# Layer 2's sums of twelve target windows begun in layer 1, a memset behind each gather, three buffers of own products

## The chip, the cores and the metric

The kernel runs on one core of a Trainium2 chip. The metric is the time of one execution on the device in microseconds (us). TensorE is called PE here, VectorE DVE, ScalarE ACT, GpSimd POOL and SyncE SP.

## The reference

Two graph layers over 3125 nodes of 256 features, with 53125 edges sorted by target. The first is an attention over the edges into each node, followed by a dense step; the second adds up the rows of the sources of a node's edges and feeds the sum to a gated unit (GRU).

```python
h = relu(layernorm(x))
# layer 1: 4 heads of 16
ZU = einsum('nd,kdr->knr', h, U); logits = (ZU[:, src] * ZU[:, dst]).sum(-1) / 4
alpha = softmax of logits over the edges of each target
agg = segment_sum(alpha[..., None] * ZU[:, src], dst)
Z_half = 0.5 * h + 0.5 * einsum('k,knr,kdr->nd', softmax(head_w), agg, U)
DZ = Z_half @ Dmat.T
x = x + relu(Z_half + 0.1 * ((Z_half - DZ @ Dmat) @ Dmat) - 0.05)
# layer 2
h = relu(layernorm(x))
red = segment_sum(h[src] + relvectors[edge_type], dst)
x = x + gru_cell(red, h, w_ih, w_hh, b_ih, b_hh)
```

## The kernel before

The nodes are cut into 25 windows of 125 targets. Each engine has its own instruction stream, written out by hand, and the streams meet at semaphores; nothing but this order and the waits decides when something runs.

**Layer 1** goes through the windows one by one in `attend(t)`, which every engine has in its own form. For window t, POOL gathers the rows of the sources of all edges, 18 gathers of 128 rows (`source_rows`, L749), into one of three buffers; it may be three windows ahead, since it waits for DVE's weighted rows of window t - 3 (`V_made`). PE makes the target rows of the next window from target one-hots (`target_rows`, L1912) and the edge sums of this one (`sum_rows`, L2013). ACT makes the target one-hots two windows ahead (`target_one_hots`, L1626 and L1628, into one buffer `ohT`, so they wait until PE has used the ones before, `zd_made`). DVE multiplies rows into logits in three pieces (`logits`, L1061), compares numbers into one-hots (`pairs_of`, L1022), divides by the sums (`weigh`, L1215) and renews x. `normalise_rows` on ACT takes the logarithm and exponential of the variance (L1697, L1699), DVE makes a shift of one column out of it (`shift`, L1248), and ACT writes the rows of layer 2 (`h2s`).

Beside this, layer 1 prepares layer 2. For a window, the count matrix says how often each of the 25 blocks of 125 sources stands in the sum of each target: `count_ahead` on PE (L2073) multiplies pair one-hots of DVE, ACT keeps the counts (`keep_staged`, L1681), SP stores them (`store_counts`). `AHEAD` (22) windows have their counts made so. The products of a window's own rows with the recurrent weights (`own_products`) are made and stored as well.

**Layer 2** is `gru(t)`. PE adds 25 products of a count block with the source rows of a block (`sum_blocks`, L2115 and L2116; a row is held as three bf16 parts, `thirds`), DVE folds the halves, PE transposes them and makes the gates (L2145), DVE and ACT do the rest. PE makes the sum of the window ahead while DVE and ACT finish the one before. POOL loads the counts of a window (`load_counts`, L768) when the sum two windows before it is done; SP loads the own products two windows ahead. For the windows behind `AHEAD`, DVE builds the pair one-hots (`pair_part`, L1029) in `gru(t)` for window t + 3, and PE makes their counts within `sum_blocks` of the window before.

Of the kernel before, what the change touches and what calls it, by code (L numbers as in the profile page):

```python
# [24 lines left out]
def gnn_kernel(nc, x, edges, U, Dmat, head_w, rel, w_ih, w_hh, b_ih, b_hh, out):  # L25
# [30 lines left out]
    with ctx:  # L56
# [8 lines left out]
        own_table = nc.dram_tensor("own_table", [N, 3 * D], fp32, kind="Internal").ap()  # L65
# [114 lines left out]
        hTw_own = sb("hTw_own", [128, CH * W])  # L180
# [8 lines left out]
        hTw = hTw_own[:, :]  # L189
# [41 lines left out]
        AHEAD = 22  # L231
# [4 lines left out]
        LATER, MOVED = 7, 16  # L236
# [5 lines left out]
        staged = [narrow(setup[0:W, staged_at:3536]), cnt_rows[0:W, :].bitcast(bf16)[:, N:2 * N]]  # L242
        any_most = sb("any_most", [W, NW, K])
# [13 lines left out]
        tmp = sb("tmp", [W, D])  # L257
        h2s = sb("h2s", [W, 2, D])
        h2T_own = sb("h2T_own", [128, CH * W])
        own_out = sb("own_out", [W, 3 * D])  # L260
        own_in = part(W, 3 * SPAN, 2 * 3 * D).rearrange("p (h d) -> p h d", h=2)
# [26 lines left out]
        st_own = sem("st_own")  # L288
        l_own = [sem(f"l_own{h}") for h in range(2)]
# [119 lines left out]
        l_first = cntT_kept  # L409
        any_in = zu3_made  # L410
# [84 lines left out]

        def own_third(t):
            return ps(6, W, D, 2 * D) if t == NW - 3 else ps(2, W, 0, D)
# [13 lines left out]
        def _(sp):  # L511
# [64 lines left out]
            def prefetch(t, h):  # L576
                load_window_behind(t, h)
                if t <= AHEAD + 1:
                    store_counts(t - 2)
                store_own(t - 2)  # L580
                store_h2(t - 1, 1 - h)

            def store_counts(t):
                sp.wait_ge(staged_kept, GROUPS_OF_FIVES * (t + 1))
                for lo, hi in SIXTEENTHS:
                    sp.dma_start(counts_table[t * W + lo:t * W + hi, :], staged[t >= LATER][lo:hi, :]
                                 ).then_inc(st_counts, 16)

            def store_own(t):
                sp.wait_ge(own_kept, 2 * t + 2)  # L590
                sp.dma_start(own_table[t * W:(t + 1) * W, :], own_out[:, :]).then_inc(st_own, 16)

            def load_first_counts():
                sp.wait_ge(oht_made, NW - 1)
                sp.wait_ge(st_counts, 32 * (AHEAD - 1))
# [39 lines left out]
            def windowed():  # L635
# [18 lines left out]
                store_counts(AHEAD - 1)  # L654
# [9 lines left out]
                load_own(0, 0)  # L664
                load_own(1, 1)
# [4 lines left out]
                for t in range(NW):  # L670
                    out_window(t, t % 2)
                    if t + 2 < NW:
                        load_own(t + 2, t % 2)
                        load_h2(t + 2, t % 2)
                sp.wait_ge(st_out, 16 * NW)

            def load_own(t, h):
                sp.wait_ge(st_own, 16 * min(t + 2, NW))
                sp.dma_start(own_in[:, h, :], own_table[t * W:(t + 1) * W, :]).then_inc(l_own[h], 16)
# [37 lines left out]
        def _(pool):  # L717
# [23 lines left out]
            def source_rows(t, i, h):  # L741
# [5 lines left out]
                for c, (a, b) in enumerate(CHUNKS):  # L747
                    for j in range(a, b):
# [3 lines left out]
                        ).then_inc(g_zs[t % 3][c], 16)  # L752

            def windowed():
# [3 lines left out]
                pool.wait_ge(st_counts, 32 * AHEAD)  # L758
# [82 lines left out]
        def _(dve):  # L841
# [306 lines left out]
            def attend_next_to_last(t, h):  # L1148
# [8 lines left out]
                weigh(t, ps(5, W, 0, SUMS))  # L1157
# [13 lines left out]
            def attend_last(t, h):  # L1171
# [4 lines left out]
                weigh(t, ps(5, W, 0, SUMS))  # L1176
# [3 lines left out]
            def attend(t, i, h):  # L1180
# [14 lines left out]
                weigh(t, ps(5, W, 0, SUMS))  # L1195
# [55 lines left out]
            def gru(t, i, h):  # L1251
# [4 lines left out]
                nc.vector.tensor_copy(redS[:, :], ps(bank, W, D, 2 * D)).then_inc(sum_kept, 1)  # L1256
                dve.wait_ge(sum_kept, 2 * t + 1)
                nc.vector.tensor_tensor(redS[:, :], redS[:, :], ps(bank, W, 0, D), ALU.add).then_inc(sum_kept, 1)
                ahead = AHEAD <= t + 3 < NW
# [6 lines left out]
                dve.wait_ge(l_own[h], 16 * (i + 1))  # L1266
                nc.vector.tensor_tensor(rz[:, h, :], ps((4, 2)[h], W, 0, 2 * D), own_in[:, h, 0:2 * D], ALU.add).then_inc(rz_sum, 1)  # L1267
# [3 lines left out]
                nc.vector.tensor_tensor(nn[:, :], rz[:, h, 0:D], own_in[:, h, 2 * D:3 * D], ALU.mult).then_inc(nn_pre, 1)  # L1271
# [173 lines left out]
        def _(act):  # L1445
# [95 lines left out]
            def attend_next_to_last(t, h):  # L1541
                exponentials(t)
                for g in range(EARLIER, GROUPS_OF_FIVES):
                    keep_staged(t - 2, g)
# [37 lines left out]
            def attend(t, i, h):  # L1582
# [6 lines left out]
                cuts(t + 1, 1 - h)  # L1589
                if t >= 2:  # L1590
# [11 lines left out]
                if counts:  # L1602
                    keep_staged(t - 1, 2)
                keep_turned(t + 1)
                if counts:
                    for g in range(3, EARLIER):
                        keep_staged(t - 1, g)

# [55 lines left out]
            def first_of_rows(t):  # L1664

                if t == 1:
                    act.wait_ge(l_bias, 96)
                nc.scalar.activation(thirds(t)[:, 0, :], flat(xs[:, :, :], t, D), ACT.Relu, bias=rsw[:, 2:3],
# [6 lines left out]
            def keep_staged(t, g):  # L1675

                a, b = fives(g)
                if t and g == 0:
                    act.wait_ge(st_counts, 32 * t)
                act.wait_ge(counts_ahead, GROUPS_OF_FIVES * t + g + 1)  # L1680
                nc.scalar.activation(staged[t >= LATER].rearrange("p (a g d) -> p g a d", a=NW, g=BW)[:, a:b, :, :],  # L1681
# [109 lines left out]
        def _(pe):  # L1791
# [147 lines left out]
            def attend(t, h):  # L1939
                pe.wait_ge(x1_made, 2 * t - 1)  # L1940
                dense_part(t)
                target_rows(t + 1)
                sum_rows(t, h)
                turn_own(t - 1)
# [15 lines left out]
                turn_row(t + 1)  # L1960
                if counts:
                    count_ahead(t - 1, 4)
# [320 lines left out]
```

## Time and profile before

| | |
|---|---|
| runs | 1009.51, 1013.38, 1013.95 us; median 1013.38 |
| profiled execution | 1000.73 us, its span 998.9 us |
| mean granted clock of PE | 0.834 of full speed |
| busy | PE 877.0, PE weight loads 698.3, DVE 636.0, ACT 416.0, POOL 486.4 us |

Busy is the time in which an engine ran compute instructions; for POOL the gathers count. Setup ends and layer 1 begins some 80 us into the span, layer 2 near 710 us. A "mean granted clock" is PE's clock over a stretch as a share of full speed: 1.00 is 2.4 GHz, 0.50 is 1.2 GHz.

### The profile page before, as it was taken

To read this page: it belongs to the slowest core of one execution; us is meant where nothing else is said; L and a number is where in the kernel's file an instruction comes from. 1 tells how busy PE (TensorE), PEld (TensorE's weight loads), DVE (VectorE), ACT (ScalarE), POOL (GpSimd) and SP (SyncE) were. 2 spreads that over 40 slices of the span, in tenths; PEclk is the share of its full clock that TensorE was granted. 3 is DMA by queue.
4 is the path that set the end of the run, shared out by engine and by line. 5 is a ranking of instruction groups with operands and counts; after the bars stand their busy time and mean duration, and the time that the engine had idled before them with its cause. 6 is when DMAs were issued, how large, how long until landed. Compare 5 with 4: busy or idle time off the path is not lost.

```text
span 998.9 us, 13880 instructions
## 1 busy us (share of the span) xinstructions
PE 877.0 (88%) x4828; PEld 698.3 (70%) x4828; DVE 636.0 (64%) x1329; ACT 416.0 (42%) x812; POOL 486.4 (49%) x525
## 2 busy tenths in 40 slices
PE   6957798959898897979979888889899999999995
PEld 5846577738688686868868777776567766677773
DVE  5353878756967969797797988954233333333853
ACT  5522455535655656564564655732211111111241
POOL 4577777777776677767667677600000010000000
PEclk9955668675956959696696987969999999999999
DMA  9365144345564464555545555541344344443211
GB/s 198 74 134 160 50 99 112 89 134 131 138 155 118 114 149 119 148 118 140 126 116 139 141 153 125 142 129 39 110 129 124 117 129 135 126 124 116 88 49 37
DMA packets 55894, 119.22 MB, mean 119 GB/s; under 512 B 15686, under 2 KB 33219, under 8 KB 52694
## 3 DMA queue, kind: packets, MB, share of 16 engines
q1 hardware_dynamic: 35402, 85.29, 26.0%
q0 software_dynamic: 19360, 32.91, 19.2%
q8 instruction: 41, 0.67, 0.3%
q10 hardware_dynamic: 1056, 0.07, 0.1%
q14 instruction: 35, 0.28, 0.1%
HBM read 84.12 MB, written 33.99 MB: 118 GB/s over the span
## 4 chain that ended last, share of the span: by engine, by line
PE 57%; DVE 25%; DMA 6%; issue 5%; SPq 4%; ACT 3%; DVEq 0%; ACTq 0%
PE bank L2116 13%; PE bank L2013 10%; PE bank L1912 10%; DVE setup L1022 7%; PE bank L2115 6%; PE bank L2145 5%; DVE zus L1022 3%; DMA shared<-in_edges 3%; PE bank L2051 3%; PE bank L2146 2%; DMA h_table<-h2s 2%; SPq L478 2%; SPq L480 1%; DVE layer L1061 1%; DVE layer L1106 1%
## 5 line engine op out<-in xcount | busy, mean ns | idle before, releaser
L749 POOL DMA_INDIRECT shared<-zu_table,src_col x306 | 299.4, 978 | 111.3 <-issue 91.4
L749 POOL DMA_INDIRECT zs_third<-zu_table,src_col x144 | 141.5, 983 | 47.4 <-issue 43.3
L1912 PEld LDWEIGHTS bank<-zus,shared 125*128 125x128 f32 x900 | 156.0, 271 | 10.4 <-issue 6.7
L1912 PE MATMUL bank<-zus,shared 125*128 125x64 f32 x900 | 155.6, 356 | 3.4 <-ACT cnt_rows L1681 1.9
L2013 PE MATMUL bank<-layer,oh 128*125 128x84 f32 x900 | 150.8, 348 | 0.4 <-DVE layer L1106 0.4
L2013 PEld LDWEIGHTS bank<-layer,oh 128*125 128x125 f32 x900 | 147.9, 263 | 0.8 <-issue 0.8
L1022 DVE TENSOR_TENSOR setup<-iota_b,bank 128x500 bf16<-128x500 bf16 (+1 forms) x224 | 124.4, 608 | 5.4 <-PE bank L2073 5.2
L1267 DVE TENSOR_TENSOR layer<-bank,shared 125x512 f32<-125x512 f32 x25 | 17.3, 692 | 122.0 <-PE bank L2146 110.0
L768 POOL DMA_DIRECT2D shared<-counts_table x22 | 11.6, 530 | 164.0 <-PE bank L2116 128.6
L1626 ACT ACTIVATE shared<-shared,node_id 125x2304 f32<-125x2304 int32 x25 | 55.2, 2209 | 52.1 <-DMA shared<-in_edges 37.0
L2073 PE MATMUL bank<-setup 128*125 128x125 bf16 x400 | 45.5, 250 | 34.2 <-DVE setup L1022 33.7
L2116 PE MATMUL bank<-wide,shared 125*125 125x512 bf16 x208 | 71.6, 382 | 0.0
L2073 PEld LDWEIGHTS bank<-setup 128*125 128x125 bf16 x400 | 40.3, 161 | 44.6 <-DVE setup L1022 39.1
L1681 ACT ACTIVATE cnt_rows<-bank 125x500 bf16<-125x500 f32 (+1 forms) x105 | 64.9, 681 | 3.7 <-PE bank L2073 2.8
L2116 PE MATMUL bank<-wide,zus 125*125 125x512 bf16 x192 | 65.1, 379 | 0.0
L1712 ACT ACTIVATE layer<-layer 125x512 f32<-125x512 f32 x25 | 15.8, 631 | 115.3 <-DVE layer L1267 115.3
L1010 DVE SCALAR_TENSOR_TENSOR oh<-iota_w,win_first,bank 128x2250 f32<-128x2250 f32 x24 | 61.1, 2548 | 0.0
L2036 PE MATMUL bank<-whhT,h2T_own 128*125 128x512 f32 x100 | 59.6, 679 | 0.0
L768 POOL DMA_DIRECT2D zus<-counts_table x20 | 10.4, 526 | 94.1 <-PE bank L2116 94.1
L1628 ACT ACTIVATE shared<-shared,ones 125x2304 f32<-125x2304 f32 x25 | 55.4, 2216 | 0.8
L2145 PE MATMUL bank<-wihT,layer 128*125 128x512 f32 x100 | 53.6, 618 | 0.0
L2115 PE MATMUL bank<-wide,shared 125*125 125x256 bf16 x195 | 53.5, 274 | 0.0
(238 smaller groups left out, 1649.8 us busy)
## 6 DMA issues: line engine op xcount, KB each, us to landing
shared<-in_edges SPq DMA_DIRECT2D x25, 1125.0 KB
counts_table<-cnt_rows SPq DMA_DIRECT2D x15, 683.6 KB
own_table<-own_out SPq DMA_DIRECT2D x25, 375.0 KB
shared<-own_table SPq DMA_DIRECT2D x25, 375.0 KB
shared<-counts_table POOLq DMA_DIRECT2D x11, 683.6 KB, 5.0
zus<-counts_table POOLq DMA_DIRECT2D x10, 683.6 KB, 5.1
shared<-zu_table,src_col POOLq DMA_INDIRECT x306, 4.5
counts_table<-setup SPq DMA_DIRECT2D x7, 683.6 KB
```

What stands on the lines that cost most here:

```text
L749: nc.gpsimd.indirect_dma_start(out=zs[t % 3][:, j * KR:(j + 1) * KR], out_offset=None, in_=zu_table, in_offset=bass.IndirectOffsetOnAxis(a ...
L1010: nc.vector.scalar_tensor_tensor(o, in0, win_first[:, bass.ds(t, 1)], col, ALU.add, ALU.is_equal).then_inc(oh_made, 1)
L1022: nc.vector.tensor_tensor(chunk(t, n, key)[:, 0:(b - a) * W].rearrange("p (g w) -> p g w", w=W), io, ps(3, 128, at + a, at + b).unsqueeze( ...
L1628: nc.scalar.activation(ohT, away, ACT.Relu, bias=ones[0:W, :], scale=-1.0).then_inc(oht_made, 1)
L1681: nc.scalar.activation(staged[t >= LATER].rearrange("p (a g d) -> p g a d", a=NW, g=BW)[:, a:b, :, :], ps(g % 2, W, 0, (b - a) * W).rearra ...
L1912: last = mm(ps(c, 128, (j - a) * KR, (j - a + 1) * KR), ohT[:, j * 128:(j + 1) * 128], zus[0:W, t, :], start=True, stop=True)
L2013: last = mm(ps(5, W, 0, SUMS), oh[:, h, j * W:(j + 1) * W], V[:, j, :], start=j == 0, stop=j == C - 1)
L2036: mm(ps(7, W, 0, 2 * D), rows, whhT[:, c, 0:2 * D], start=False, stop=c == CH - 1)
L2073: last = mm(ps(g % 2, W, k * W, (k + 1) * W), chunk(t, n, 0)[:, k * W:(k + 1) * W], chunk(t, n, 1)[:, k * W:(k + 1) * W], start=True, stop ...
L2115: mm(ps(bank, W, 0, D), rows, v[:, 2, :], start=False, stop=False)
L2116: last = mm(ps(bank, W, 0, 2 * D), rows, v[:, 0:2, :].rearrange("p m d -> p (m d)"), start=a == 0, stop=a == NW - 1)
L2145: mm(ps((4, 2)[h], W, 0, 2 * D), rows, wihT[:, c, 0:2 * D], start=c == 0, stop=c == CH - 1)
```

## The change

Twelve windows (`PARTS`, targets 7 to 18 in windows, 875 to 2374 in nodes) have 8 to 14 of their 25 blocks added up in layer 1 by `begin_sum` on PE, from the counts that still lie in the staging buffer. ACT copies the part, SP stores it as a fourth column group of `own_table`, and layer 2 starts its sum at the block behind; DVE adds the part where it copied before. `AHEAD` falls to 20. Own products are loaded three windows ahead into three buffers, each load in two pieces. A memset of an unused tile of 54 x 240 stands behind each gather. On ACT, `target_one_hots` goes ahead of `normalise_rows`; the transposes of the own rows and of the next window's rows become neighbours and are kept by one copy.

```diff
-        AHEAD = 22
+        AHEAD = 20
+        PARTS = range(7, AHEAD - 1)
+        MOST = 14
+        def begun(t):
+            return min(t + 1, MOST) if t in PARTS else 0
...
+        def edge_sums(t):
+            return ps(4, W, 2 * 128, 2 * 128 + SUMS) if t else ps(5, W, 0, SUMS)
+        def one(t):
+            return min(begun(t) + 5, NW)
+        def two(t):
+            return min(begun(t) + LEAD, NW)
...
+            def store_part(t):
+                sp.wait_ge(part_kept, nth_part(t))
+                sp.dma_start(own_table[t * W:(t + 1) * W, 3 * D:4 * D], part_out).then_inc(st_part, 16)
...
                         ).then_inc(g_zs[t % 3][c], 16)
+                        pool.wait_ge(idle_set, t * C + j + 1)
+                        nc.gpsimd.memset(idle[:, :], 0.0).then_inc(idle_set, 1)
...
             def load_counts(t):
+                at = begun(t) * W
                 for lo, hi in SIXTEENTHS:
-                    pool.dma_start(many[t % 2][lo:hi, :], counts_table[t * W + lo:t * W + hi, :]).then_inc(l_counts[t % 2], 16)
+                    pool.dma_start(many[t % 2][lo:hi, at:], counts_table[t * W + lo:t * W + hi, at:]).then_inc(l_counts[t % 2], 16)
...
             def gru(t, i, h):
+                if t not in PARTS:
+                    whole_sum(t)
...
+                if t + 1 in PARTS:
+                    whole_sum(t + 1)
...
+                if t - 3 in PARTS:
+                    keep_part(t - 3)
                 if t >= 2:
                     keep_own_gates(t - 2)
+                target_one_hots(t + 2, i + 1, h)
                 normalise_rows(t - 1, 1 - h)
                 first_of_rows(t - 1)
-                target_one_hots(t + 2, i + 1, h)
-                own_transposed(t - 1)
+                own_and_next_transposed(t)
...
+            def begin_sum(t, lo, hi):
+                if t not in PARTS:
+                    return
+                if lo == 0:
+                    pe.wait_ge(staged_kept, GROUPS_OF_FIVES * (t + 1))
+                    pe.wait_ge(last_third, t + 1)
+                    pe.wait_ge(a_col, 3 * len(GROUPS))
+                    if nth_part(t) > 1:
+                        pe.wait_ge(part_kept, nth_part(t) - 1)
+                for a in range(lo, min(hi, begun(t))):
+                    for m in range(3):
+                        last = mm(ps(5, W, 0, D), staged_in(t)[:, a * W:(a + 1) * W], thirds(a)[:, m, :],
+                                  start=a == 0 and m == 0, stop=a == begun(t) - 1 and m == 2)
+                    if a == begun(t) - 1:
+                        last.then_inc(part_made, 1)
...
+            def turn_own_and_next(t):
+                pe.wait_ge(h2_made, t)
+                pe.wait_ge(hrow_made, t + 2)
+                for c in range(CH):
+                    last = tr(ps(7, 128, (CH + c) * W, (CH + c + 1) * W), hrow[:, c * 128:(c + 1) * 128], ident[0:W, 0:W])
+                last.then_inc(hrow_turned, 1)
+                turn_own(t - 1)
```

The order of ACT in a window of layer 1 before, from the copies of own products (`own_out`) on: the norm (`rsw`), the rows (`h2s`, `wide`), then the target one-hots (`shared`).

```order
L1618 ACTIVATE own_out<-bank 125x512
L1697 ACTIVATE rsw<-mvw,eps_col 125x1 [waits var_made]
L1699 ACTIVATE rsw<-rsw 125x1 [waits ln_made]
L1703 ACTIVATE h2s<-xs,rsw 125x256 [waits h2s_free,rsw_made]
L1668 ACTIVATE wide<-xs,rsw 125x256
L1626 ACTIVATE shared<-shared,node_id 125x2304 [waits zd_made2,l_bc0]
L1628 ACTIVATE shared<-shared,ones 125x2304 [waits away_made]
L1611 ACTIVATE h2T_own<-bank 128x250 [waits own_turned]
```

The same stretch of ACT in the changed kernel.

```order
L1679 ACTIVATE wide<-bank 125x256 [waits st_part,h2T_made]
L1689 ACTIVATE own_out<-bank 125x256 [waits st_own,own_made]
L1690 ACTIVATE own_out<-bank 125x512
L1698 ACTIVATE shared<-shared,node_id 125x2304 [waits zd_made2,l_bc0]
L1700 ACTIVATE shared<-shared,ones 125x2304 [waits away_made]
L1771 ACTIVATE rsw<-mvw,eps_col 125x1 [waits var_made]
L1773 ACTIVATE rsw<-rsw 125x1 [waits ln_made]
L1777 ACTIVATE h2s<-xs,rsw 125x256 [waits h2s_free,rsw_made]
L1742 ACTIVATE wide<-xs,rsw 125x256
L1673 ACTIVATE turned<-bank 128x500 [waits own_turned,hrow_turned]
```

The one-hots, which wait for PE's target rows (`zd_made2`), moved ahead of the norm; the first row is the copy of a part. On DVE nothing moved: `shift` still stands behind the first of three logit pieces and waits for `ln_made`.

The order of PE at the end of a window of layer 1 in the changed kernel: the last own products (`whhT,turned`), the count groups 3 to 6 (L2179) and the begun sums (L2054), here 11 blocks, then the next window's dense products (`VV`).

```order
L2140 MATMUL bank<-whhT,turned 125x256
L2179 MATMUL bank<-setup 125x125 [waits staged_kept,pairs_ahead]
L2179 MATMUL bank<-setup 125x125 x3
L2054 MATMUL bank<-wide,setup 125x256 [waits a_col,h2T_kept,last_third,staged_kept]
L2054 MATMUL bank<-wide,setup 125x256 x20
L2179 MATMUL bank<-setup 125x125 [waits staged_kept,pairs_ahead]
L2179 MATMUL bank<-setup 125x125 x3
L2054 MATMUL bank<-wide,setup 125x256 x12
L2179 MATMUL bank<-setup 125x125 [waits staged_kept,pairs_ahead]
```

Before, two transposes stood in the place of the first begun sums and nothing in that of the second.

## Rows read from the trace of the kernel before

**Rows 1.** Chain of waits in order of time: start us, us, what.
```profile
118.01 2.04 PE bank L2051 x4
...
658.85 1.81 PE bank L2051 x4
...
926.84 1.05 PE bank L2145 x2
938.21 1.05 PE bank L2145 x2
951.25 1.05 PE bank L2145 x2
```

**Rows 2.** Stretches: length, then PE, PEld, DVE, ACT, POOL; clock, DMA, GB/s.
```profile
399.60:427.00 27.40, 25.09 (x124) 22.09 (x123) 19.81 (x40) 13.88 (x26) 20.56 (x22) 0.65 0.55 140
427.00:447.60 20.60, 16.56 (x123) 13.42 (x124) 19.64 (x40) 13.56 (x27) 14.22 (x15) 0.96 0.54 124
...
850.00:900.00 50.00, 50.00 (x274) 35.16 (x273) 19.42 (x43) 6.76 (x14) 4.17 (x8) 1.00 0.40 123
```

**Rows 3.** Timeline of PE, DVE and ACT, fast window from 427 us.
```profile
428.37 4.20 PE L1912 MATMUL bank<-zus,shared 125*128 125x64 f32 x36 [0.28 <-ACT cnt_rows L1681]
...
447.07 0.79 PE L2073 MATMUL bank<-setup 128*125 128x125 bf16 x5 [2.63 <-DVE setup L1022]
...
432.81 0.15 DVE L1248 SCALAR_TENSOR_TENSOR rsw<-mvw,rsw 125x1 f32<-125x1 f32 x1
...
437.05 0.15 DVE L1215 TENSOR_SCALAR den<-bank 125x4 f32<-125x4 f32 x1
...
430.31 0.28 ACT L1697 ACTIVATE rsw<-mvw,eps_col 125x1 f32<-125x1 f32 x1
430.63 0.20 ACT L1699 ACTIVATE rsw<-rsw 125x1 f32<-125x1 f32 x1
...
434.04 2.20 ACT L1626 ACTIVATE shared<-shared,node_id 125x2304 f32<-125x2304 int32 x1
436.27 2.22 ACT L1628 ACTIVATE shared<-shared,ones 125x2304 f32<-125x2304 f32 x1
```

**Rows 4.** Timeline of PE in layer 2, every sixth block's first matmul.
```profile
827.17 0.27 PE L2115 MATMUL bank<-wide,shared 125*125 125x256 bf16 x1
...
829.12 0.27 PE L2115 MATMUL bank<-wide,shared 125*125 125x256 bf16 x1
```

**Rows 5.** DMA issues: line, engine, count, KB each, median us to landing.
```profile
zus<-counts_table POOLq DMA_DIRECT2D x10, 683.6 KB, 5.1
```

**Rows 6.** Groups of DVE: count, busy us, mean ns, idle before them.
```profile
L1029 DVE TENSOR_TENSOR shared<-iota_b,key_col 128x1500 bf16<-128x1500 bf16 (+1 forms) x6 | 10.7, 1781 | 0.0
...
L1029 DVE TENSOR_TENSOR oh<-iota_b,low_col 128x3125 bf16<-128x3125 bf16 x3 | 10.2, 3410 | 0.0
```

**Rows 7.** Timeline of ACT and DVE, slow window from 399.6 us.
```profile
409.25 2.22 ACT L1626 ACTIVATE shared<-shared,node_id 125x2304 f32<-125x2304 int32 x1 [1.61 <-PE bank L1912]
...
416.79 0.16 DVE L1215 TENSOR_SCALAR den<-bank 125x4 f32<-125x4 f32 x1 [4.11 <-PE bank L2013]
```

**Rows 8.** Groups of POOL: the gathers.
```profile
L749 POOL DMA_INDIRECT shared<-zu_table,src_col x306 | 299.4, 978 | 111.3 <-issue 91.4 <-DVE layer L1106 17.3 <-DMA zu_table<-zus 2.6
L749 POOL DMA_INDIRECT zs_third<-zu_table,src_col x144 | 141.5, 983 | 47.4 <-issue 43.3 <-DVE layer L1106 4.2
```

**Rows 9.** Timeline of POOL (memsets, gathers) and of DVE.
```profile
2.08 0.94 POOL L737 MEMSET wide<- 16x1024 f32 x1
2.97 0.15 POOL L738 MEMSET L<- 128x80 f32 x1
...
47.59 0.96 POOL L749 DMA_INDIRECT shared<-zu_table,src_col  x1 [2.55 <-DMA zu_table<-zus]
...
428.90 1.02 POOL L749 DMA_INDIRECT shared<-zu_table,src_col  x1 [2.35 <-DVE layer L1106]
...
427.28 1.35 DVE L1106 TENSOR_TENSOR layer<-shared,bank 128x1152 f32<-128x1152 f32 x1 [0.30 <-ACT bank L1537]
```

More of the change, by code:

```diff
@@ L179, in gnn_kernel @@
         hrow_own = sb("hrow_own", [W, D])
-        hTw_own = sb("hTw_own", [128, CH * W])
+        turned = sb("turned", [128, 2 * CH * W])
         rem = sb("rem", [W, D])
@@ L242, in gnn_kernel, with staged_in, second_buffer, stored @@
         staged = [narrow(setup[0:W, staged_at:3536]), cnt_rows[0:W, :].bitcast(bf16)[:, N:2 * N]]
+        PARTS = range(7, AHEAD - 1)
+        MOST = 14
+        part_out = wide[0:W, EARLY * 3 * D // 2:NW * D]
+        def staged_in(t):
+            return staged[second_buffer(t)]
+        def second_buffer(t):
+            return t >= PARTS[0] and t % 2 == 1
+        def stored(t):
+            return 32 * sum(second_buffer(n) == second_buffer(t) for n in range(t + 1))
+        def begun(t):
+            return min(t + 1, MOST) if t in PARTS else 0
+        def nth_part(t):
+            return t - PARTS[0] + 1
         any_most = sb("any_most", [W, NW, K])
@@ L257, in gnn_kernel @@
         tmp = sb("tmp", [W, D])
+        idle = sb("idle", [3 * C, 240])
         h2s = sb("h2s", [W, 2, D])
-        h2T_own = sb("h2T_own", [128, CH * W])
         own_out = sb("own_out", [W, 3 * D])
-        own_in = part(W, 3 * SPAN, 2 * 3 * D).rearrange("p (h d) -> p h d", h=2)
+        own_in = [part(W, 3 * SPAN + n * 4 * D, 4 * D) for n in range(2)] + [zs[2][0:W, 0:4 * D]]
         banks = [ctx.enter_context(nc.psum_tensor(f"bank{i}", [128, 512], fp32)) for i in range(8)]
@@ L663, in windowed @@
                 sp.wait_ge(V_made, NW + CREDIT)
-                load_own(0, 0)
-                load_own(1, 1)
+                for t in range(3):
+                    load_own(t)
                 load_h2(0, 0)
@@ L1602, in attend, with own_and_next_transposed, keep_part @@
                 if counts:
[L1603 to L1606, printed above, removed]
+                    for g in range(2, EARLIER):
                         keep_staged(t - 1, g)
+            def own_and_next_transposed(t):
+                act.wait_ge(hrow_turned, t + 2)
+                act.wait_ge(own_turned, t)
+                nc.scalar.activation(turned[:, :], ps(7, 128, 0, 2 * CH * W), ACT.Copy).then_inc(own_rows, 1)
+            def keep_part(t):
+                act.wait_ge(part_made, nth_part(t))
+                if nth_part(t) > 1:
+                    act.wait_ge(st_part, 16 * (nth_part(t) - 1))
+                nc.scalar.activation(part_out, ps(5, W, 0, D), ACT.Copy).then_inc(part_kept, 1)
             def own_transposed(t):
@@ L2045, in turn_row, with dense_part @@
                 last.then_inc(hrow_turned, 1)
-            def dense_part(t):
-                pe.wait_ge(hTw_kept, t + 1)
+            def dense_part(t, behind_own=0):
+                if behind_own:
+                    pe.wait_ge(own_rows, behind_own)
+                elif not (isinstance(t, int) and t == NW - 1):
+                    pe.wait_ge(hTw_kept, t + 1)
                 for c in range(CH):
@@ L2094, in sum_blocks @@
                 for a in range(lo, hi):
-                    if a == 0:
+                    if a == begun(t):
                         if t == 0:
@@ L2113, in sum_blocks @@
                     rows = (many[t % 2] if t else first_many)[:, a * W:(a + 1) * W]
-                    if a:
+                    if a > begun(t):
                         mm(ps(bank, W, 0, D), rows, v[:, 2, :], start=False, stop=False)
-                    last = mm(ps(bank, W, 0, 2 * D), rows, v[:, 0:2, :].rearrange("p m d -> p (m d)"), start=a == 0, stop=a == NW - 1)
-                    if not a:
+                    last = mm(ps(bank, W, 0, 2 * D), rows, v[:, 0:2, :].rearrange("p m d -> p (m d)"), start=a == begun(t),
+                              stop=a == NW - 1)
+                    if a == begun(t):
                         mm(ps(bank, W, 0, D), rows, v[:, 2, :], start=False, stop=False)
@@ L2127, in gru @@
                 if t:
-                    sum_blocks(t, LEAD, NW)
+                    sum_blocks(t, two(t), NW)
                 if t and more:
-                    sum_blocks(t + 1, 0, 5)
+                    sum_blocks(t + 1, begun(t + 1), one(t + 1))
                 pe.wait_ge(sum_kept, 2 * t + 2)
@@ L2137, in gru @@
                 if more:
-                    sum_blocks(t + 1, 5, LEAD)
+                    sum_blocks(t + 1, one(t + 1), two(t + 1))
                 pe.wait_ge(red_kept, 2 * t + 2)
```

99 lines of the change are left out of this document (64 added, 35 removed).

## The prediction

> **What bounds the kernel now.** I read the chain of waits first, for the pace of the windows, then stretches of single windows, and last the timelines; shares of the whole span are means over two layers with different limits. In the chain, the dense products that open a window of layer 1 stand at 118.01 (window 1) and 658.85 (window 23): 22 windows in 540.84 us, 24.58 us each [rows 1]. In layer 2 the gate products stand 11.37 us apart, and 13.04 us where the counts of a later window are still to be made [rows 1].
>
> The reader is to see two kinds of layer 1 windows in the stretches [rows 2]. A slow one takes 27.40 us at a mean granted clock of 0.65, with PE busy 25.09. A fast one takes 20.60 us at 0.96, and there DVE is busy 19.64 of it: at full clock DVE is the bound, with no room. A slow window begins after PE waited 2.63 us for DVE at the end of the window before [rows 3]. In layer 2 PE is busy all 50.00 us of a stretch at clock 1.00, while DVE works 19.42 [rows 2]; so work taken from PE there comes off the span.
>
> **Layer 2, what goes.** Targets 7 to 18 begin 8, 9, 10, 11, 12, 13 and six times 14 blocks in layer 1: 147 blocks. Six blocks on PE take 829.12 - 827.17 = 1.95 us [rows 4], 0.325 each: **-47.8 us**. A window with 11 blocks is then 11.37 - 14 x 0.325 = 6.8 us. Under that length must fit DVE's work, 19.42 x 11.37 / 50 = 4.4 us, and the load of the next counts, which lands 5.1 us after its issue with all 25 blocks and carries 11 now [rows 5]: both fit, the load with 1.7 us to spare.
>
> **Layer 2, what comes.** Counts made ahead go from 22 windows to 20, so two more windows are of the 13.04 kind: **+3.3 us**. DVE builds the pairs for those three windows ahead, 3.41 + 2 x 1.78 = 7.0 us each [rows 6], now in windows 17 and 18 too, which are short: 4.4 + 7.0 = 11.4 us of DVE against 6.8. The first can use DVE's idle 2.4 us, the next can't, and PE behind has some catching up: between 0 (all absorbed by the following window of 25 blocks) and 9.2 (twice 4.6), I take **+7**. Layer 2 in sum: -37.5 us. The sum op that replaces a copy (both read one bank and write 256 columns) and the split loads of own products cost nothing there; they lie beside PE, and own products are asked for three windows early.
>
> **Layer 1, the order on ACT.** The two operations that make target one-hots now stand ahead of the logarithm and exponential of the row norm. They wait for PE's target rows of the same window, and DVE's one-column `shift` waits for the exponential. Behind `shift` on DVE stand the last two logit pieces, two pair groups, the division by the sums, and everything that PE needs after its edge sums (transposed logits, means). In the fast window [rows 3] PE's target rows end at 428.37 + 4.20 = 432.57. Today the one-hots run 434.04 to 436.27 + 2.22 = 438.49 (4.45 us), and the logarithm began at 430.31 and the exponential at 430.63. In the new order the one-hots end at 432.57 + 4.45 = 437.0, logarithm and exponential take 0.32 + 0.20, and `shift`, today at 432.81, starts at 437.5: 4.7 us late on an engine that had 0.96 us to spare in the whole window. So the fast window becomes about 25.3 us. In a slow one the one-hots already wait for PE until 409.25 [rows 7]; with their 4.45 us and the 0.52, `shift` is at 414.2, and from `shift` to the division lie 437.05 - 432.81 = 4.24 us of DVE work [rows 3]: 418.5 instead of 416.79 [rows 7], 1.7 us late, so 29.1. Alternating as today the mean is 27.2.
>
> **Layer 1, the sums begun.** Begun blocks add 0.325 us each on PE at full clock, 4.55 us for 14 and 4.0 in the mean of the 12 windows, twice that at half clock. They stand between the count groups at the window's end, where PE waits 2.63 us today [rows 3]; 1.4 to 2 us stick out, so at full clock 26.7 us, and up to 29 if the new wait in mid-window lowers the clock for the products behind it. Below nothing they can't go by themselves; what they might give back by the clock is the second rival. The copy of the part on ACT and its store by SP lie on engines that wait; the one turned copy of 500 columns replaces two of 250.
>
> **Layer 1, the memset.** 450 memsets of 240 columns on POOL, each behind a gather. A gather with the 0.30 us ahead of it costs (299.4 + 91.4 + 141.5 + 43.3) / 450 = 1.279 us [rows 8], 23.0 us for 18, just under today's 24.58. A memset of 240 columns is not in the trace. From 80 columns (0.15) and 1024 columns (0.94) [rows 9] it comes to 0.15 + 160 x 0.79 / 944 = 0.28 us. The bounds: nothing, if it fits into the 0.30 us gap ahead of the next gather; 0.60, if it gets a gap of its own. The gap looks like the gather's own start: a gather that DVE releases at 428.63 (the end of L1106, 427.28 + 1.35) starts at 428.90 [rows 9], with the same 0.27, while of the memsets at the program's start the second begins at 2.97, before the first's 2.08 + 0.94 are over. So I take the upper of the two near bounds and add it whole: 1.279 + 0.28 = 1.56 us, with a little for the wait on the memset before it 1.57; 28.3 us for 18. The Trainium skill (Perfetto Trace Analysis, GPSIMD Engine Instruction) advises timing such instructions by their start-to-start spacing, since their spans are unreliable, and calls the queue strict first in, first out; by that the gap belongs to the gather and the sum is the same, and only by the drawn gap would the memset be free. Three row buffers let POOL run at most three windows ahead, so in the long run the window can't be shorter than 28.3. Checked at the start: gathers begin at 47.59 [rows 9]; the 54 for windows 0 to 2 end at 47.59 + 54 x 1.57 = 132.4, and window 1, begun at 118, wants the last of them some 15 us in. The pace holds from there.
>
> **The sum.** What ends last in layer 1 is the pace of the gathers, 28.3 us, above the 25.3 to 29 that ACT, DVE and PE need: 22 x (28.3 - 24.58) = **+81 us**. The windows without counts (21 and 22) have less work but the same pace. With layer 2: 81 - 37.5 = +43.5 us. The profiled execution took 1000.73 us (its span 998.9 and 1.8 around it); so 1044 in its frame. The median of the runs, 1013.38, lies 12.65 above that execution; I put the difference on the median: 1013.4 + 43.5 = **1057 us**.
>
> **Rivals.** *The memset is hidden* in the gap ahead of a gather. Then POOL needs 23.0 us a window and ACT, DVE and PE set the pace: 8 windows at about 28 (the first ones lost some us to late loads today as well), 12 at 28, 2 without pairs at 19: 598 against 540.8, +57, with layer 2 +20: 1033, still slower. For it: the gap is as long as the memset. Against it: the 0.27 after a release.
>
> *The clock stays up, and it is faster.* The begun sums fill the wait that stands ahead of every slow window [rows 3], so target rows and edge sums run at full clock in all windows. With the memset hidden as well, 8 windows at 26, 12 at 26.4 and 2 at 19 make 563, +22, and -37.5 in layer 2 gives -15: 998 us. Should the full clock win back the whole of what the change adds to the windows, so that they stay at 24.58, it is 1013.4 - 37.5 = 976. It decides where the windows of layer 1 come below 24.58 + 37.5 / 22 = 26.3 us. For it: today's mean of 24.58 lies midway between the two kinds, so about half the windows are fast already, and in a fast one PE is busy 16.56 of 20.60 [rows 2]. Against it: the memset must cost under 0.18 us, and DVE's 4.7 us is there at full clock too; the wait that is filled at the end comes back in mid-window.
>
> *The memset costs a gap of its own*: 1.88 us a gather, 33.8 us a window, +200: above 1150.
>
> **Chances.** Forecast 0.42, the memset hidden but slower 0.20, the clock case 0.33, the own gap 0.05; of the second and the third a part lies within 0.5%. Half a per cent, 5 us, is about what a measurement of this kernel can tell from no change (its three runs spread by 4.4). Faster 0.31, same 0.08, slower 0.61. The range reaches from the clock case with windows as today, 976, to the forecast with 0.02 us more for each memset (450 x 0.02 = 9 us): 1066. The forecast's own range is 1040 to 1066.
>
> **What would show it.** Starts of gathers 1.57 us apart, POOL without waits, windows of 28.3 us with little spread: forecast. Starts 1.28 apart or POOL waiting for DVE in each window: the memset does not set the pace. `shift` should start 4.5 to 5 us behind the end of the target rows, with DVE idle ahead of it. In layer 2, windows 13 to 16 should be 6.8 us apart, 17 and 18 longer, 19 to 23 at 13. I am wrong if layer 1's windows stay under 26.3 us: then either the memset or the wait of `shift` was priced too high.

## The result, and the profile after

The changed kernel takes 1044.6 us (median of ten runs, 1041.74 to 1052.03). It is **slower**: 1.0508 times the kernel before, 95% interval 1.0453 to 1.0562. Ten runs of the kernel before lie between 988.54 and 1013.95, wider than the three shown above; the ratio compares the faster ones of both, and the medians of all ten (1005.4 before) would give 1.039. The forecast was 1057. The profiled execution took 1050.67 us, 49.9 more than that of the kernel before; there the forecast was 1044.

Layer 1 lost and layer 2 won, as forecast. In the chain of waits of the changed kernel (start us, us, what) the dense products that open windows 1 and 23, as in [rows 1]:

```profile
117.00 2.04 PE bank L2157 x4
...
749.01 1.71 PE bank L2157 x4
```

22 windows take 632.01 us, 28.73 each, against 24.58 before: +91.2 us. Everything else together gives 49.9 - 91.2 = -41.3. Two stretches of the kernel before show where that lies, window 23 of layer 1 and then layer 2 from its first gate products to the end; behind them the same two of the changed kernel (columns as in [rows 2]):

```profile
658.64:692.87 34.23, 33.42 (x172) 28.52 (x171) 14.92 (x30) 9.10 (x26) 2.19 (x4) 0.71 0.35 99
708.42:998.93 290.51, 278.22 (x1530) 193.81 (x1529) 121.11 (x232) 49.17 (x96) 19.81 (x38) 0.99 0.35 109
...
748.81:775.12 26.31, 25.44 (x170) 20.65 (x169) 14.46 (x30) 7.80 (x21) 2.19 (x4) 0.95 0.37 99
790.55:1048.87 258.32, 238.83 (x1286) 163.49 (x1285) 132.91 (x238) 56.48 (x110) 17.86 (x34) 0.97 0.36 104
```

So layer 2 gives 258.3 - 290.5 = -32.2, and window 23 another -7.9.

What the windows wait for is another matter. Stretches of the changed kernel, as in [rows 2]: a window near the end of layer 1, and 2.2 us within it.

```profile
612.55:643.34 30.79, 25.86 (x168) 20.76 (x166) 20.09 (x42) 14.34 (x26) 22.95 (x36) 0.78 0.46 108
...
630.00:632.20 2.20, 2.20 (x4) 1.04 (x4) 2.20 (x7) 0.38 (x2) 1.88 (x4) 0.50 0.90 115
```

POOL is busy 22.95 of 30.79 us: it does not set this window's length. The timeline of POOL (start us, us, what) shows why:

```profile
379.06 0.95 POOL L798 DMA_INDIRECT shared<-zu_table,src_col  x1 [0.16 <-issue]
380.01 0.31 POOL L803 MEMSET idle<- 54x240 f32 x1
380.49 0.95 POOL L798 DMA_INDIRECT shared<-zu_table,src_col  x1 [0.16 <-issue]
```

Gathers start 1.43 us apart, not 1.57. The memset takes 0.31 us, but the gap ahead of the next gather is 0.16 instead of 0.30. 18 gathers need 25.7 us, below 28.73. The waits of the changed kernel (us in total, times, longest) confirm that POOL now and then waits for DVE, and name a long wait of DVE; the last line is the same wait in the kernel before:

```profile
DVE rsw L1301 <- ACT rsw L1773: 124.9, 24, 9.1
...
POOL shared L798 <- DVE layer L1159: 21.1, 5, 5.8
...
POOL zs_third L798 <- DVE layer L1159: 10.6, 2, 5.4
...
DVE rsw L1248 <- ACT rsw L1699: 1.2, 2, 0.6
```

The same window in the timelines of PE, ACT and DVE, beside [rows 3]:

```profile
613.75 4.20 PE L1986 MATMUL bank<-zus,shared 125*128 125x64 f32 x36
617.79 4.11 PE L2107 MATMUL bank<-layer,oh 128*125 128x84 f32 x36
623.86 0.44 PE L2115 MATMUL bank<-ident,hrow_own 125*128 125x125 f32 x2 [1.96 <-ACT h2s L1777]
...
627.36 0.86 PE L1993 MATMUL bank<-ident,L 128*72 128x128 f32 x3 [2.85 <-DVE L L1117]
...
630.12 2.07 PE L2139 MATMUL bank<-whhT,turned 128*125 128x512 f32 x2
...
637.80 2.88 PE L2054 MATMUL bank<-wide,setup 125*125 125x256 bf16 x21
...
640.75 2.46 PE L2054 MATMUL bank<-wide,setup 125*125 125x256 bf16 x21
...
618.05 2.22 ACT L1698 ACTIVATE shared<-shared,node_id 125x2304 f32<-125x2304 int32 x1 [2.25 <-PE bank L1986]
620.30 2.22 ACT L1700 ACTIVATE shared<-shared,ones 125x2304 f32<-125x2304 f32 x1
622.42 0.28 ACT L1771 ACTIVATE rsw<-mvw,eps_col 125x1 f32<-125x1 f32 x1
622.73 0.20 ACT L1773 ACTIVATE rsw<-rsw 125x1 f32<-125x1 f32 x1
...
622.96 0.16 DVE L1301 SCALAR_TENSOR_TENSOR rsw<-mvw,rsw 125x1 f32<-125x1 f32 x1 [5.20 <-ACT rsw L1773]
```

This is a ring. PE's target rows end at 617.95; ACT's one-hots wait for them and take until 622.5; logarithm and exponential follow; DVE's `shift` has waited 5.20 us. What needs `shift` comes late: PE stands idle 1.96 us until ACT has written the rows (`h2s`), and 2.85 us until DVE has the last logits (`L`). The target rows had run at full clock (4.20 us); after this idle time the first own products run at half of it (granted clock 0.50, 2.07 us for two matmuls). The begun sums follow, then the next window's dense products and target rows, and the ring closes. No engine is busy all the time.

Layer 2, gate products of windows 16 to 19 (PE) and the start of the pairs that DVE builds in windows 17 and 18:

```profile
934.64 1.12 PE L2252 MATMUL bank<-wihT,layer 128*125 128x512 f32 x2
...
941.45 1.12 PE L2252 MATMUL bank<-wihT,layer 128*125 128x512 f32 x2
...
952.11 1.12 PE L2252 MATMUL bank<-wihT,layer 128*125 128x512 f32 x2
...
971.32 1.12 PE L2252 MATMUL bank<-wihT,layer 128*125 128x512 f32 x2
...
942.12 3.41 DVE L1082 TENSOR_TENSOR oh<-iota_b,low_col 128x3125 bf16<-128x3125 bf16 x1
...
953.37 3.41 DVE L1082 TENSOR_TENSOR oh<-iota_b,low_col 128x3125 bf16<-128x3125 bf16 x1
```

Short windows are 6.8 us apart; the two with pairs take 10.7 and 19.2 us.

### The profile page after: what moved, and what is told of

It is laid out like the page before. It is cut to its first block, busy times and chain, and to the rows that moved or that the text cites. A ratio compares the mean times of both kernels' runs of the same rounds, so it can differ in the third digit from the quotient of the medians.

```text
span 1048.9 us, 14699 instructions
## 1 busy us (share of the span) xinstructions
PE 881.0 (84%) x4975; PEld 675.8 (64%) x4975; DVE 638.2 (61%) x1307; ACT 423.3 (40%) x798; POOL 624.6 (60%) x971
## 4 chain that ended last, share of the span: by engine, by line
PE 59%; ACT 12%; DVE 12%; DMA 7%; issue 3%; SPq 3%; POOL 2%; ACTq 0%; DVEq 0%
PE bank L1986 10%; PE bank L2222 8%; PE bank L2139 7%; ACT shared L1698 5%; PE bank L2054 5%; ACT shared L1700 5%; DVE setup L1075 4%; PE bank L2252 4%; PE bank L2221 4%; DMA shared<-in_edges 4%; PE bank L2179 3%; PE bank L2140 3%; PE bank L2253 2%; PE bank L2169 2%; POOL shared L798 2%
## 5 line engine op out<-in xcount | busy, mean ns | idle before, releaser
L803 POOL MEMSET idle<- 54x240 f32 x450 | 143.2, 318 | 0.3
L1986 PEld LDWEIGHTS bank<-zus,shared 125*128 125x128 f32 x900 | 119.3, 217 | 16.1 <-issue 12.2
L1986 PE MATMUL bank<-zus,shared 125*128 125x64 f32 x900 | 121.2, 302 | 7.5 <-ACT setup L1755 3.2
L2107 PE MATMUL bank<-layer,oh 128*125 128x84 f32 x900 | 117.5, 296 | 0.4 <-DVE layer L1159 0.4
L2107 PEld LDWEIGHTS bank<-layer,oh 128*125 128x125 f32 x900 | 114.9, 212 | 0.8 <-issue 0.8
L1755 ACT ACTIVATE setup<-bank 125x500 bf16<-125x500 f32 (+1 forms) x91 | 57.3, 682 | 88.7 <-PE bank L2179 88.7
L2139 PE MATMUL bank<-whhT,turned 128*125 128x512 f32 x100 | 90.8, 1006 | 0.0
L1698 ACT ACTIVATE shared<-shared,node_id 125x2304 f32<-125x2304 int32 x25 | 55.4, 2216 | 86.5 <-PE bank L1986 49.9
L1993 PE MATMUL bank<-ident,L 128*72 128x128 f32 x75 | 20.7, 412 | 57.2 <-DVE L L1117 56.2
L2179 PEld LDWEIGHTS bank<-setup 128*125 128x125 bf16 x400 | 49.6, 195 | 19.4 <-DVE setup L1075 9.9
L2140 PEld LDWEIGHTS bank<-whhT,turned 128*125 128x125 f32 x100 | 29.3, 293 | 44.9 <-issue 44.9
L2179 PE MATMUL bank<-setup 128*125 128x125 bf16 x400 | 50.8, 281 | 8.5 <-DVE setup L1075 6.8
L1755 ACT ACTIVATE cnt_rows<-bank 125x500 bf16<-125x500 f32 (+1 forms) x49 | 31.4, 683 | 53.6 <-PE bank L2179 53.6
```

Of the source, the lines that this page charges most:

```text
L803: nc.gpsimd.memset(idle[:, :], 0.0).then_inc(idle_set, 1)
L1698: nc.scalar.activation(away, dst_bc[h], ACT.Abs, bias=node_id[0:W, t:t + 1], scale=-1.0).then_inc(away_made, 1)
L1755: nc.scalar.activation(staged_in(t).rearrange("p (a g d) -> p g a d", a=NW, g=BW)[:, a:b, :, :], ps(g % 2, W, 0, (b - a) * W).rearrange("p ...
L1986: last = mm(ps(c, 128, (j - a) * KR, (j - a + 1) * KR), ohT[:, j * 128:(j + 1) * 128], zus[0:W, t, :], start=True, stop=True)
L2107: last = mm(edge_sums(t), oh[:, h, j * W:(j + 1) * W], V[:, j, :], start=j == 0, stop=j == C - 1)
L2139: mm(ps(7, W, 0, 2 * D), rows, whhT[:, c, 0:2 * D], start=False, stop=c == CH - 1)
```

## The experiments

Two edits of the change are candidates for the 91 us: the memset and the order on ACT. Each ratio below is to the kernel before as it ran beside that experiment (medians 1014.8 us for runs 1 to 4, 1014.6 for 5 to 8, 1014.2 for 9 to 11). The changed kernel ran beside 1005.4, so differences of some 10 us between kernels of different groups are not to be read from the medians.

**1. Without the memset** (from the changed kernel)

```diff
-                        pool.wait_ge(idle_set, t * C + j + 1)
-                        nc.gpsimd.memset(idle[:, :], 0.0).then_inc(idle_set, 1)
```

> The changed kernel without the memset behind each gather (and without its wait). Theory memset (the forecast): the pace of gathers and memsets sets layer 1's windows, so without it they fall from the 28.7 us of the changed kernel's trace to some 27 us, and the time from 1045 to about 1010. Theory one-hots (the order on ACT: the norm's logarithm waits behind the one-hots, DVE stalls 5.2 us a window in that trace, and POOL is free to run ahead since its pitch of 1.425 us makes only 25.65 us a window): the windows stay at 28.7 and the time within 0.5% of 1045.

Measured 1044.9 us, ratio 1.0399 (1.0265 to 1.0534) beside 1.0508 for the changed kernel: no change clear of the noise. The 22 windows show it better, 629.88 / 22 = 28.63 us each against 28.73. POOL now only waits more for DVE (waits of this kernel), and DVE's wait for the exponential is what it was:

```profile
117.73:747.61 629.88, 519.84 (x3088) 412.40 (x3089) 426.10 (x855) 302.69 (x548) 381.65 (x397) 0.76 0.44 110
...
DVE rsw L1299 <- ACT rsw L1771: 125.8, 24, 9.2
...
POOL shared L798 <- DVE layer L1157: 72.0, 11, 9.1
```

The forecast's bound is refuted: here the memset costs 0.1 us a window.

**2. The norm first again** (from the changed kernel, memset kept)

```diff
-                target_one_hots(t + 2, i + 1, h)
                 normalise_rows(t - 1, 1 - h)
                 first_of_rows(t - 1)
+                target_one_hots(t + 2, i + 1, h)
                 own_and_next_transposed(t)
```

> The changed kernel with one edit undone: on ACT the norm (logarithm, exponential, rows) stands ahead of the one-hots again; memset and begun sums stay. Theory memset: the windows stay near 28, the time within 1% of 1045. Theory one-hots: DVE's 125 us of waiting for the exponential go; windows fall until the next bound, which is then the pitch of gather and memset, 18 x 1.425 = 25.65 us: 22 x (28.7 - 25.65) = 68 us less, about 977 us, below the kernel before.

Measured 987.7 us, ratio 0.9802 (0.9690 to 0.9914). DVE's wait for the exponential is gone, and the next bound shows. The 22 windows in one stretch, and waits of this kernel:

```profile
117.90:686.81 568.91, 489.98 (x3089) 404.93 (x3090) 424.15 (x858) 298.58 (x552) 504.99 (x790) 0.81 0.48 122
...
DVE layer L1114 <- DMA shared<-zu_table,src_col: 43.6, 11, 8.0
```

568.91 / 22 = 25.86 us a window, within 0.2 of the 25.7 that 18 gathers with memset need. DVE waits for gathered rows, and POOL, which waited 31.7 us for DVE in the changed kernel, never does here. So the pace of gathers and memsets is the bound now; run 3 tests it.

**3. Both undone**: edits 1 and 2 together.

> Both undone: no memset, and the norm ahead of the one-hots; begun sums, loads and transposes as changed. Theory memset: most of the gain over the changed kernel comes here and in the run without the memset alike. Theory one-hots with the memset as second bound: against the run with only the order undone the floor of 25.65 us is gone and windows fall to 24.6 or less (before's mean), 22 us or more below it, about 950 us. If the begun sums on PE bound the windows instead, it equals the run with the order undone.

Measured 942.8 us, ratio 0.9333 (0.9219 to 0.9447). The 22 windows, one window with 14 begun blocks, and its first own products on PE:

```profile
117.65:647.50 529.85, 477.03 (x3088) 406.74 (x3089) 423.27 (x858) 297.49 (x552) 383.22 (x397) 0.83 0.51 131
...
515.14:536.92 21.78, 20.20 (x168) 17.71 (x166) 19.68 (x42) 14.01 (x26) 16.60 (x18) 1.00 0.57 152
...
527.78 1.12 PE L2137 MATMUL bank<-whhT,turned 128*125 128x512 f32 x2
```

529.85 / 22 = 24.08 us a window. The one with 14 blocks takes 21.78 us at clock 1.00, with PE busy 20.20 and DVE 19.68, where the changed kernel has 30.8 at 0.78; the own products take 1.12 us here against 2.07. The four kernels side by side, medians in us:

| | memset | no memset |
|---|---|---|
| one-hots first | 1044.6 | 1044.9 |
| norm first | 987.7 | 942.8 |

The memset costs 44.9 us with the norm first and nothing that can be told with the one-hots first: two bounds, of which the longer shows.

**4. The kernel before with only the memset**: the two lines of edit 1 behind its gathers.

> The kernel before with nothing but the memset and its wait behind each gather. Theory memset as forecast: 1.57 us a gather, windows 28.3, +81 us, about 1085. With the pitch of 1.425 us seen in the changed kernel's trace: the floor is 25.65 us against a mean window of 24.58, at most +24 us, about 1030; less if the slow windows of 27.4 us hide it, more if POOL waits for DVE's buffers in between.

Measured 1028.0 us, ratio 1.0208 (1.0091 to 1.0325), beside 1014.8 for the kernel before in the same runs. The 22 windows:

```profile
117.91:692.78 574.87, 483.23 (x2697) 402.35 (x2698) 438.10 (x885) 304.15 (x576) 510.49 (x798) 0.75 0.48 119
```

26.13 us a window: the floor of 25.7 and a little more, nowhere near 28.3. POOL never waits for DVE here either. (25.7 goes by the undisturbed spacing of 1.43 us; the sum over all 450 gathers, memsets and gaps of this run, 654.0 us, gives 1.453 and 26.15.)

**5. The kernel before with only the one-hots first**: edit 2 the other way round.

> The kernel before with one edit: on ACT the one-hots stand ahead of the norm. If the order alone costs what undoing it gave in the run without memset (1045 against 943, about 100 us), windows stay at 27 to 31 us with no fast ones, and the time is 1070 to 1110. The prediction's step for this order (25.3 in fast windows, 29.1 in slow ones, mean 27.2) gives 22 x 2.6 = +58, about 1070. If the order only hurts together with the begun sums, within 2% of 1014.

Measured 1074.7 us, ratio 1.0714 (1.0634 to 1.0793), beside 1014.6: +60 us. The 22 windows, a shorter and a longer one, and the wait:

```profile
116.81:733.99 617.18, 484.35 (x2697) 373.05 (x2698) 440.56 (x885) 307.38 (x576) 384.71 (x397) 0.74 0.44 111
434.56:460.49 25.93, 19.76 (x123) 15.19 (x123) 19.91 (x40) 13.96 (x27) 17.29 (x18) 0.80 0.49 117
460.49:488.21 27.72, 21.72 (x124) 16.35 (x123) 19.91 (x40) 13.99 (x27) 17.29 (x18) 0.75 0.49 119
...
DVE rsw L1248 <- ACT rsw L1699: 120.8, 24, 9.5
```

617.18 / 22 = 28.05 us a window. The fast windows of 20.3 us are gone: the first seven take 27 to 32 us, and all behind them are near 26 or 28. This edit alone makes the kernel slower than the whole change does.

**6. The norm cut in two**, no memset: logarithm and exponential ahead of the one-hots, the rows behind.

```diff
-                normalise_rows(t - 1, 1 - h)
-                first_of_rows(t - 1)
+                exponent_of_variance(t - 1)
                 target_one_hots(t + 2, i + 1, h)
+                rows_of_norm(t - 1, 1 - h)
+                first_of_rows(t - 1)
```

> The changed kernel without memset, and ACT's norm cut in two: logarithm and exponential ahead of the one-hots, the rows that ACT writes from the norm (two writes, 1.1 us) and the copy of the turned rows behind them. Theory shift: the whole cost of the order is DVE's wait for the exponential, which is gone here: within 2% of 943. Theory rows: PE's turned rows, which come late behind the one-hots, cost as much: 980 or more. If both are needed, in between.

Measured 959.1 us (952.12 to 970.27), ratio 0.9550 (0.9411 to 0.9689). Of the 102 us between 1044.9 and 942.8, 86 go with the exponential's place alone, and with it DVE's wait (1.2 us in all, as in the kernel before). The other 16 may come with the late rows, for which PE now waits, 43.4 us in all; that is not shown, since the profiled execution, the fastest of the four, has only 3.8 us more in its 22 windows than that of run 3.

```profile
529.39 0.43 PE L2120 MATMUL bank<-ident,hrow_own 125*128 125x125 f32 x2 [1.16 <-ACT h2s L1782]
```

**7. A memset of 60 columns**, norm first:

```diff
-                        nc.gpsimd.memset(idle[:, :], 0.0).then_inc(idle_set, 1)
+                        nc.gpsimd.memset(idle[:, 0:60], 0.0).then_inc(idle_set, 1)
```

> The changed kernel with the norm first (988 us) and the memset cut from 240 columns to 60. In the changed kernel's trace a gather takes 0.95, the memset 0.31 and the gap 0.16, pitch 1.425; without memset the gap is 0.30, so the memset costs its length less 0.14. By that a memset of some 0.13 us is free: pitch 1.25, 22.5 us a window, time within 2% of 943. If any memset costs a fixed amount and the columns nothing, the pitch stays 1.42 and the time 988.

Measured 938.2 us, ratio 0.9381 (0.9280 to 0.9482): as without any memset. POOL in this kernel:

```profile
405.46 0.16 POOL L803 MEMSET idle<- 54x60 f32 x1
405.78 0.95 POOL L798 DMA_INDIRECT zs_third<-zu_table,src_col  x1 [0.16 <-issue]
406.73 0.16 POOL L803 MEMSET idle<- 54x60 f32 x1
```

Start to start 1.27 us, against 1.25 without. Both memsets cost their length less the 0.14 by which the gap shrinks.

**8. Two begun blocks a window** instead of 8 to 14 (`MOST = 2`), no memset, norm first.

> The changed kernel without memset and with the norm first (943 us), and only 2 blocks begun in each of the twelve windows instead of 8 to 14: 123 blocks go back to layer 2. Theory free: the begun sums fill time in which PE waited, so layer 1 stays and layer 2 is 123 x 0.325 = 40 us longer, 983 us. Theory clock: they also keep PE's clock up at the window's end, so without them slow windows of 27 us return where that run has 20 to 22 us; six or more of twelve windows at +6 us make 35 us more, about 1018. Theory cost: they lengthen layer 1 by some 1.5 us a window, and the time is about 965.

Measured 986.6 us, ratio 0.9752 (0.9620 to 0.9884), with runs from 973.78 to 1007.28. The median is 44 above run 3, near the 40 that layer 2 gets back (37.8 us outside the 22 windows, by the two traces). Its profiled execution, the fastest of the four, has these 22 windows:

```profile
117.74:638.60 520.86, 438.33 (x2720) 357.78 (x2720) 421.76 (x858) 296.28 (x552) 385.37 (x397) 0.82 0.51 133
```

23.68 us a window at clock 0.82, against 24.08 at 0.83 in run 3: the twelve windows with begun blocks take 267.5 us together with two blocks each and 271.6 with 8 to 14 (run 3), and seven of them take 20 to 21 us. So in this execution the windows are as fast without the begun sums, which are nearly free. The longer runs may have had more slow windows, which no trace shows; their spread is too wide to say more.

**9. Two begun blocks in the changed kernel** (memset and one-hots first as changed, `MOST = 2`).

> The changed kernel as it is (memset and one-hots first), with only 2 blocks begun in each of the twelve windows. Layer 2 gets 123 blocks back, +40 us. If the begun sums lie in the same chain as the one-hots (PE's window end, dense products, target rows, one-hots, norm, shift), layer 1's last windows fall from the 31 us of the changed kernel to the 27.7 us of the kernel before with one-hots first: up to 3 us in each of twelve windows, some -25 us, 1060 in all. If they fill idle time of PE here as well, 1085.

Measured 1061.4 us, 17 more than with 8 to 14 blocks and not 40, though by the ratio, 1.0456 (1.0412 to 1.0500), it is no slower than the changed kernel. The traces are clearer. In order: the 22 windows of this run, one of its late windows, its windows 15 to 20 together, and the same six windows of the changed kernel, which begins 14 blocks in each of them:

```profile
118.60:731.23 612.63, 495.89 (x2720) 380.08 (x2721) 426.39 (x858) 303.21 (x552) 516.56 (x808) 0.72 0.47 114
...
549.97:577.41 27.44, 22.45 (x129) 16.99 (x129) 19.92 (x40) 14.30 (x27) 22.84 (x36) 0.75 0.49 120
...
522.48:687.10 164.62, 133.79 (x770) 101.14 (x769) 119.50 (x240) 85.77 (x155) 137.15 (x216) 0.75 0.50 120
...
519.56:704.82 185.26, 155.69 (x987) 125.07 (x986) 120.87 (x242) 86.04 (x156) 137.35 (x217) 0.78 0.44 107
```

The mean is 612.63 / 22 = 27.85 us; late windows take 27.4 where the changed kernel has 30.8 with 14 blocks. Inside the ring the begun sums are not free: with two blocks the 22 windows are 632.0 - 612.6 = 19.4 us shorter. All of that lies in the six windows that begin 14 blocks (20.6 us); the six that begin 8 to 13 differ by 2.9 us together. Why the cost sets in there was not tried.

**10. The turned rows ahead of the one-hots**, no memset: `own_and_next_transposed(t)` moved one place up, behind `first_of_rows`.

> The changed kernel without memset and with the norm first (943 us), and the copy of the turned rows also ahead of the one-hots on ACT, so that only the one-hots themselves, which PE wants a window later, stand last. PE waits for that copy, up to 1.4 us in a window where the one-hots are late. If that wait is on the path, up to 22 us less, 921; if DVE sets the pace of the windows, within 0.7% of 943.

Measured 983.3 us, ratio 0.9663 (0.9598 to 0.9729): 40 us worse than run 3, where the expectation was no change or a gain. The copy waits for transposes that PE makes only behind its edge sums, and holds up the one-hots, and behind them the counts that PE waits for:

```profile
419.29 0.59 ACT L1671 ACTIVATE turned<-bank 128x500 f32<-128x500 f32 x1 [3.06 <-PE bank L2120]
419.77 2.21 ACT L1696 ACTIVATE shared<-shared,node_id 125x2304 f32<-125x2304 int32 x1
...
425.31 0.41 PE L2177 MATMUL bank<-setup 128*125 128x125 bf16 x4 [2.95 <-ACT cnt_rows L1753]
```

It is the changed kernel's mistake again, with another instruction in front.

**11. All blocks that can be begun** (`MOST = 22`: windows 14 to 18 begin 15 to 19 blocks), no memset, norm first.

> The same kernel (no memset, norm first) with the cap of 14 blocks lifted: windows 14 to 18 begin 15 to 19 blocks, 15 blocks more. Layer 2 can gain 15 x 0.325 = 4.9 us at most, less in windows 17 and 18, which DVE's pairs of the windows ahead hold at 10.7 and 17.8 us; layer 1 pays up to 4.9 us. Within 0.7% of 943.

Measured 932.7 us (928.47 to 935.84), ratio 0.9191 (0.9143 to 0.9240): the fastest kernel here, below both. It is 10 us under run 3, twice what 15 blocks can save in layer 2, and the expectation of no change missed it. The intervals of the two ratios overlap, and the traces do not put the gain on the blocks: layer 2's gate products, first to last, take 239.8 us instead of 241.0, and the 22 windows are 12.2 us shorter, of which 10.4 lie in window 4, where no block is begun. What the 15 blocks are worth stays open.

## Why the prediction came out

**The forecast's time held, its cause did not; that it held was luck.** The forecast said that the memset sets the pace of layer 1. Run 1 took the memset away and nothing changed. What sets the pace is the step that the forecast had worked out as the second longest, ACT's order, at nearly the length that the memset was to have: 28.73 us a window instead of 28.3.

**The memset** is the step that failed. Its own length, 0.28 us, was close (0.31). Wrong was that "the gap looks like the gather's own start" and is added whole: behind a memset 0.14 of the 0.30 us goes, and a gather with its memset costs 1.43 us instead of 1.57. The two bounds of the text, 0 and 0.60, held the truth, 0.18; taking the upper of the near ones gave 28.3 us a window instead of 25.7, just enough to put POOL ahead of ACT. The drawn gap after a release (0.27) was read as proof that none of the gap can overlap; it only shows how long a released gather took to start. The Trainium skill (Perfetto Trace Analysis, GPSIMD Engine Instruction) says to time such instructions by start-to-start spacing. The traces agree that this is the number to go by: 1.25, 1.27 and 1.43 us for no, 60 and 240 columns, and 18 x 1.43 = 25.7 us against 25.86 measured in run 2. But the spacing without a memset did not tell how much of it a memset can use, and that the gap belongs to the gather was the prediction's own step: neither this advice nor the strict order that it names (which the page states under Tensor Engine Instruction) says so.

**The order on ACT** was right in its mechanism and a little low in its size. `shift` was to start 4.5 to 5 us behind the end of the target rows: 622.96 - 617.95 = 5.0. The forecast for the window was a mean of 27.2 us, +58; alone, in run 5, the mean is 28.05, +76 in its 22 windows. (The medians give +60 there, beside runs of the kernel before some 14 us longer than the traced one.) The two kinds that the mean was made of are not there: no 25.3 and 29.1 in turn, but about 26 and 28.

**The sums begun in layer 1** were to stick out by 1.4 to 2 us a window, or to make a window of up to 29 us where the new wait lowers the clock in mid-window. The second came, and more: idle 1.96 and 2.85 us, own products at half clock, and 30.8 us with 14 blocks. With the norm first the sums fit in nearly free. These 3.4 us in each of six windows, in series with ACT's ring, are what carried the mean from 27.85 (run 9) to 28.73, slightly above the 28.3 that the memset was to set.

**Layer 2** was forecast at -37.5 and gave -32.2. Windows 13 to 16 at 6.8 us: as worked out. Windows 17 and 18: 10.7 - 6.8 and 19.2 - 13.0 make 10.1 us, where I took 7 and bounded it by 9.2; less of it was caught up than I allowed. Behind the last gate products the end of the kernel took 15.2 us instead of 11.4, and the first interval between gate products 12.3 instead of 13.8; neither was in the sum. The -7.9 of window 23 of layer 1 was not forecast either. It is no gain of the begun sums: runs 4 and 5, with layer 2 as before, have 25.4 us there.

**The rivals.** The hidden memset, still slower, is nearest to what happened: partly hidden, and not the bound; its 1033 lacked the 3.4 us of the windows with 14 blocks. The windows below 26.3 us that the clock case asked for come only with the norm first: 25.86 with the memset (run 2), 24.08 at a mean clock of 0.83 without it (run 3). Its reason fell, though. With two begun blocks the windows are as fast (run 8). And the wait on which it rested stands ahead of fast windows as well, here of the one that begins at 427.00 in the kernel before:

```profile
426.51 0.66 PE L2073 MATMUL bank<-setup 128*125 128x125 bf16 x5 [2.31 <-DVE setup L1022]
```

So this wait does not tell slow windows from fast ones. What makes run 3's windows 0.5 us shorter than the 24.58 of the kernel before was not tried; moved transposes, two windows of counts less and the second staging buffer are left.

**The median** came out 12 us below the forecast and the profiled execution 7 above it. The difference was put on the median of three runs, 12.65 us above the profiled one; ten runs have their median at 1005.4. The forecast difference of 43.5 stands between 39.2 by the medians and 49.9 by the profiled executions; in these three misses partly cancel: +91.2 instead of +81 in the 22 windows, -32.2 instead of -37.5 in layer 2, and some -9 us around them that no term had.

## What to carry to other kernels

An instruction that waits for another engine held up all that stood behind it in its queue (in these runs two one-hots held a logarithm and an exponential of 0.5 us, and DVE lost 125 us by it): before moving one forward, list what the queue's next instructions release, and look for a one-column operation among them, since its length says nothing of who waits for it. Where two edits each stretch the same loop, the time shows the longer bound, not their sum: undo them one at a time and together before you judge either. And when two bounds lie within 10% of each other, as 28.3 and 27.2 did here, a forecast of the time can be right for the wrong reason, and only a run with one of the two undone tells.

## What the runs showed that I had not expected

A gap in front of a POOL gather is not a fixed cost: 0.30 us behind another gather, 0.16 behind a memset of 60 or of 240 columns. By these numbers a memset of up to about 0.14 us should be free there, an estimate; the nearest that ran, 0.16 us in run 7, costs 0.02 (1.27 us from start to start against 1.25).

A wait of 1.96 and 2.85 us of PE in the middle of a window (granted clock of the window 0.78) cost twice, once as idle time and once as own products at 2.07 instead of 1.12 us; in run 3 a window whose PE is busy 20.20 of 21.78 us ran at 1.00.
